# Down blocks as half-precision products, with routing and normalisation moved between engines

**Trace summary.** The page is one execution under the profiler, slowest core; times in us unless marked ns, Lnnn a source line. Parts: engine busy times, 40 slices in busy tenths (PEclk is TensorE's granted clock), DMA queues, the critical chain, the costliest instruction groups (busy, mean ns, idle before and its releaser), DMA issues.

```text
span 317.2 us, 7398 instructions
## 1 busy us (share of the span) xinstructions
PE 289.5 (91%) x2093; PEld 227.6 (72%) x2093; DVE 245.3 (77%) x945; ACT 161.6 (51%) x374; POOL 86.9 (27%) x191
## 2 busy tenths in 40 slices
PE   6893989999999999997999999997999999998690
PEld 4472767878878777876778777876778777886590
DVE  0478677888898888848899888858899888896553
ACT  2215274646556555645566555644566555655430
POOL 2002222133232323213232322223232322242211
PEclk9999899999999999999999999999999999999988
DMA  6211111020030303030030303030030301010101
GB/s 174 92 66 36 33 34 35 0 79 24 18 85 2 100 2 99 3 101 0 8 92 0 100 0 99 1 100 1 2 98 0 100 0 33 1 34 2 33 17 52
DMA packets 20669, 13.96 MB, mean 44 GB/s; under 512 B 1440, under 2 KB 18336, under 8 KB 20640
## 3 DMA queue, kind: packets, MB, share of 16 engines
q1 hardware_dynamic: 20208, 13.58, 14.6%
q10 hardware_dynamic: 432, 0.07, 0.1%
HBM read 9.45 MB, written 4.19 MB: 43 GB/s over the span
## 4 chain that ended last, share of the span: by engine, by line
PE 69%; DVE 11%; issue 8%; ACT 6%; POOL 3%; DMA 1%; POOLq 0%; DVEq 0%; SPq 0%; ACTq 0%
PE bank_y L726 20%; PE bank_h L718 16%; PE bank_o L767 11%; PE bank_s L746 9%; PE bank_a L733 4%; DVE g_sb L542 3%; ACT rootT L418 3%; PE bank_b L814 3%; PE bank_a L738 2%; DVE stats L570 2%; PE bank_b L738 2%; DMA xT<-XT 1%; PE bank_b L836 1%; ACT probsT L361 1%; DVE neg_max L558 1%
## 5 line engine op out<-in xcount | busy, mean ns | idle before, releaser
L726 PE MATMUL bank_y<-down_sb,r 128*128 128x128 f32 x768 | 105.0, 281 | 0.0
L726 PEld LDWEIGHTS bank_y<-down_sb,r 128*128 128x128 f32 x768 | 95.7, 193 | 12.1 <-issue 7.2
L718 PE MATMUL bank_h<-x1T,up_parts 128*128 128x512 f16 x288 | 78.2, 381 | 2.2 <-DVE g_sb L542 0.7
L373 ACT ACTIVATE r<-g_sb 128x512 f32<-128x512 f32 x96 | 60.2, 627 | 30.2 <-PE bank_y L726 23.3
L542 DVE SCALAR_TENSOR_TENSOR g_sb<-bank_h,rootT 128x512 f32<-128x512 f32 x64 | 42.1, 679 | 15.8 <-ACT rootT L418 15.3
L746 PE MATMUL bank_s<-xT,wT 128*128 128x512 f32 (+3 forms) x120 | 44.8, 458 | 3.6 <-ACT probsT L361 3.6
L767 PEld LDWEIGHTS bank_o<-vn,probsT 128*128 128x128 f32 x320 | 39.5, 198 | 8.2 <-issue 6.2
L767 PE MATMUL bank_o<-vn,probsT 128*128 128x128 f32 x320 | 40.0, 282 | 1.7 <-POOL vn L323 1.4
L361 ACT ACTIVATE probsT<-bank_s,shift 128x512 f32<-128x512 f32 (+3 forms) x60 | 31.9, 535 | 18.3 <-DVE shift L564 18.3
L718 PEld LDWEIGHTS bank_h<-x1T,up_parts 128*128 128x128 f16 x288 | 27.0, 99 | 18.9 <-DVE g_sb L542 5.8
L323 POOL TENSOR_TENSOR vn<-v_sb,prob_inv 128x512 f32<-128x512 f32 x15 | 16.3, 1088 | 84.5 <-DVE prob_inv L646 84.5
(11 more groups left out here) (112 smaller groups left out, 377.7 us busy)
## 6 DMA issues: line engine op xcount, KB each, us to landing
xT<-XT SPq DMA_DIRECT2D x16, 256.0 KB, 2.9
x_sb<-X SPq DMA_DIRECT2D x16, 256.0 KB, 3.2
out<-z_out SPq DMA_DIRECT2D x16, 256.0 KB, 2.3
up_sb<-up SPq DMA_DIRECT2D x1, 384.0 KB, 4.6
down_sb<-down SPq DMA_DIRECT2D x1, 384.0 KB, 5.4
wq_sb<-Wq SPq DMA_DIRECT2D x1, 64.0 KB, 2.2
wk_sb<-Wk SPq DMA_DIRECT2D x1, 64.0 KB, 2.3
bvr<-bv ACTq DMA_DIRECT2D x1, 64.0 KB, 3.3
```

Of the source, the lines that this page charges most:

```text
L373: act.activation(r2[b % 3][:], g_sb[b % 2][:], ACT.Square).then_inc(r2_set, 1)
L718: last = pe.matmul(bank_h[b % 2][:], up_parts[:, w, b], x1T[par][:, x], start=(n == 0), stop=(n == 2))
L726: last = pe.matmul(bank_y[:, t * E:(t + 1) * E], r2[b % 3][:, t * P:(t + 1) * P], down_sb[:, b], start=(b == 0 and t == 0), stop=(b == NB ...
```

**Old kernel.**

| | before |
|---|---|
| median of 3 runs | 319.32 us (318.94 to 319.77) |
| the profiled execution's own time | 319.07 us |
| its span in the profile | 317.2 us |
| TensorE busy (matmul) | 289.5 us, 91% |
| VectorE busy | 245.3 us, 77% |
| ScalarE busy | 161.6 us, 51% |
| GpSimd busy | 86.9 us, 27% |
| share of TensorE in the chain that ended last | 69% |

**Reference program.**

```python
# attention
q, k, v = X @ Wq.T + bq, X @ Wk.T + bk, X @ Wv.T + bv
scores = where(j > i, -inf, q @ k.T / sqrt(E))
x = layernorm(X + softmax(scores, axis=-2) @ v)
# experts
s = sigmoid(x @ gate_weight.T); biased = s + gate_bias
group_score = sum of the two largest of biased in each of two groups of four
masked = biased where the group is the better one, else 0
idx = the two largest of masked;  w = s[idx] / (sum + 1e-20) * 2.5
r2 = relu(x @ up[e].T) ** 2
routed = sum over e of w[e] * (r2 @ down[e].T)
shared = relu(x @ shared_up.T) ** 2 @ shared_down.T
out = layernorm(x + routed + shared)
```

**Modification.** The down weights are scaled and split into high and low half-precision parts once, at the start, as the up weights were. ScalarE squares each gated block twice: into `r2` in single precision and into the high part in half precision. GpSimd subtracts the two into the low part, and TensorE multiplies twelve pairs of 128x128 half-precision tiles per block. Adding the gate bias, the pair sums and the masking by group move from VectorE to GpSimd, the output's normalisation moves from VectorE to ScalarE. The order of the list of every engine is new, the loads of the first tokens are issued from another queue, and more warming matmuls run at the start.

```diff
+SPLIT = (0, 1, 2, 3, 4, 5)
+    NS = len(SPLIT)
+    NSLOT = 3 if NS % 3 == 0 else NS
+        down_parts = sb("down_parts", [P, 2, NS, E], F16)
+        r2_parts = [sb(f"r2_parts{i}", [P, 2, T], F16) for i in range(NSLOT)]
 # sync, scalar: loads
-            sp.dma_start(xT[0][:], XT[0]).then_inc(xT_in[0], 16)
+            act.dma_start(xT[0][:], XT[0]).then_inc(xT_in[0], 16)
+            sp.wait_ge(xT_in[0], 16)
             sp.dma_start(gate_sb[:], gateT).then_inc(ups_in, 16)
             sp.dma_start(up_sb[:], up).then_inc(ups_in, 16)
+            sp.dma_start(down_sb[:], down).then_inc(downs_in, 16)
 # gpsimd
+            def biased_scores(q):
+                pool.tensor_tensor(biased[:], score[:], gbias..., ALU.add)
+                pool.tensor_tensor(pair_sum[:, :, 0:3], fours[:, :, 0:3], fours[:, :, 1:4], ALU.add)
+                pool.tensor_tensor(pair_sum[:, :, 3:5], fours[:, :, 0:2], fours[:, :, 2:4], ALU.add)
+                pool.tensor_tensor(pair_sum[:, :, 5], fours[:, :, 0], fours[:, :, 3], ALU.add)
+            def keep_groups(q):
+                pool.tensor_tensor(masked..., fours, fours_mask, ALU.mult)
+            def low_part(q, b):
+                i = SPLIT.index(b)
+                after(pool, r2_set, NB, q.k, b + 1)
+                pool.tensor_tensor(r2_parts[i % NSLOT][:, LO], r2[b % 3][:], r2_parts[i % NSLOT][:, HI], ALU.subtract)\
+                    .then_inc(r2_lo, 1)
+            def step(k, A, B, C, D):
+                if D: low_part(D, 3)
+                if D: low_part(D, 4)
+                if C: routing_weight(C)
+                if D: low_part(D, 5)
+                if C: root_of_weight(C)
+                if C: low_part(C, 0)
+                if C: low_part(C, 1)
+                if D: z_rstd(D)
+                if C: low_part(C, 2)
+                if A and k != 0: scale_values(A)
+                if B: biased_scores(B)
+                if B: keep_groups(B)
+                if B: rank_differences(B)
+                if A: y_rstd(A)
 # scalar
+            def normalise_z(q):
+                after(act, z_scale, 4, q.k, 4)
+                after(act, stored[q.par], 16, q.half, 16)
+                for t in range(NT):
+                    last = act.activation(z_out[q.par][:, t, :], z_sb[:, t, :], ACT.Identity, bias=z_shift[:, t:t + 1],
+                                          scale=rstd[1][:, t:t + 1])
+                last.then_inc(z_set, 1)
+            def square(q, b):
+                after_gated(act, q, b)
+                after_r2_read(act, q, b - 3)
+                    act.activation(r2[b % 3][:], g_sb[b % 2][:], ACT.Square)
+                    after(act, down_done, NB, q.k, SPLIT[i - NSLOT] + 1 + (i - NSLOT) // NS * NB)
+                    act.activation(r2_parts[i % NSLOT][:, HI], g_sb[b % 2][:], ACT.Square).then_inc(r2_set, 1)
 # vector: the order of its list
+                if A: invert_sums(A)
+                if C: gated(C, 4)
+                if B: route_link(B, 0)
+                if B: route_link(B, 1)
+                if B: route_link(B, 4)
+                if B: route_link(B, 5)
+                if C: gated(C, 5)
+                if A: attended(A)
 # tensor
             def down_block(q, b):
-                after(pe, r2_set, NB, c, b + 1)
+                    after(pe, r2_lo, NS, q.k, i + 1)
                     for t in range(NT):
-                    last = pe.matmul(bank_y[:, t * E:(t + 1) * E], r2[b % 3][:, t * P:(t + 1) * P], down_sb[:, b], ...)
+                        for n, (w, r) in enumerate(PRODUCTS):
+                            last = pe.matmul(bank_y[:, t * E:(t + 1) * E], r2_parts[i % NSLOT][:, r, t * P:(t + 1) * P],
+                                             down_parts[:, w, i], ...)
+            def step(k, A, B, C, D):
+                if B: attend(B)
+                if A and k != 2: project(A)
+                if C: up_block(C, 0)
+                if A: values(A, 0)
+                if A: scores(A, 0)
+                if C: up_block(C, 1)
+                if A: scores(A, 1)
+                if D: down_block(D, 3)
+                if A: values(A, 1)
+                if D: down_block(D, 4)
+                if A: scores(A, 2)
+                if D: down_block(D, 5)
+                if B: turn_x1(B)
+                if C: up_block(C, 2)
+                if C: turn_root(C)
+                if C: up_block(C, 3)
+                if A: scores(A, 3)
+                if C: down_block(C, 0)
+                if C: up_block(C, 4)
+                if C: down_block(C, 1)
+                if B: gate_logits(B)
+                if C: up_block(C, 5)
+                if C: down_block(C, 2)
```

More of the change, by code:

```diff
@@ L12 @@
+from collections import namedtuple
 from contextlib import ExitStack
@@ L34 @@
 HI, LO = 0, 1
+Seq = namedtuple("Seq", "k ring par half")
+SPLIT = (0, 1, 2, 3, 4, 5)
 def layer_program(nc, X, XT, Wq, Wk, WvT, bq, bk, bv, gateT, gate_bias, up, down, out):
@@ L42, in layer_program @@
     SH = NB - 4
+    NS = len(SPLIT)
+    NSLOT = 3 if NS % 3 == 0 else NS
+    WHOLE = [b for b in range(NB) if b not in SPLIT]
     GROUP = NX // 2
@@ L184, in after_alone, with seq, is_one_of, score_bank @@
                 eng.wait_ge(signal, count)
-        def after_gated(eng, c, b):
+        def seq(turn, n):
+            return Seq(turn * 4 + n, n % 4, n % 2, turn * 2 + n // 2)
+        s = [seq(0, n) for n in range(SEQ)]
+        def is_one_of(q, *numbers):
+            return isinstance(q.k, int) and q.k in numbers
+        def score_bank(q, j):
+            return bank_h[j % 2] if j >= 2 and is_one_of(q, 0, 1) else bank_s[j % 2]
+        def up_bank(q, b):
+            return bank_s[b % 2] if b >= 4 and is_one_of(q, SEQ - 2, SEQ - 1) else bank_h[b % 2]
+        def after_gated(eng, q, b):
             if 0 <= b < SH:
-                after(eng, relu_set, SH, c, b + 1)
+                after(eng, relu_set, SH, q.k, b + 1)
             elif b >= SH:
-                after(eng, g_set, NB - SH, c, b - SH + 1)
+                after(eng, g_set, NB - SH, q.k, b - SH + 1)
             elif b < 0:
[L193 to L201, removed]
+                after(eng, g_set, NB - SH, q.k, b + 1)
+        def after_r2_read(eng, q, b):
+            if b % NB in SPLIT:
+                after(eng, r2_lo, NS, q.k, SPLIT.index(b % NB) + 1 + b // NB * NS)
+            else:
+                after(eng, down_done, NB, q.k, b + 1)
         def run(eng, step):
             for k in range(4):
-                step(k, k % 4, k // 2, "ABCD"[:k + 1])
+                step(k, *(s[k - n] if k >= n else None for n in range(4)))
             with eng.Fori(1, SEQ // 4) as turn:
                 for n in range(4):
-                    step(turn * 4 + n, n, turn * 2 + n // 2, "ABCD")
-            for n, k in enumerate(range(SEQ, SEQ + 3)):
-                step(k, k % 4, k // 2, "ABCD"[n + 1:])
+                    step(None, *(seq(turn, n - i) for i in range(4)))
+            for k in range(SEQ, SEQ + 3):
+                step(k, *(s[k - n] if k - n < SEQ else None for n in range(4)))
         block = ctx.enter_context(nc.Block())
@@ L226, in _, with load, store @@
             sp.dma_start(gbias[:], row(gate_bias).to_broadcast([P, NX])).then_inc(experts_in, 16)
-            sp.dma_start(down_sb[:], down).then_inc(experts_in, 16)
             sp.dma_start(x_sb[1][:], tokens(X, 1)).then_inc(x_in[1], 16)
[L230 to L245, removed]
-            for k in range(4):
[L248 to L253, removed]
+            def load(q):
+                after(sp, s_made, NT, q.k - 2, NT)
+                after(sp, v_made, 2, q.k - 2, 2)
+                sp.dma_start(xT[q.par][:], XT[bass.ds(q.k, 1)].rearrange("a p t -> (a p) t")).then_inc(xT_in[q.par], 16)
+                after(sp, y_set, 1, q.k - 2, 1)
+                sp.dma_start(x_sb[q.par][:], tokens(X, q.k)).then_inc(x_in[q.par], 16)
+            def store(q):
+                after(sp, z_set, 1, q.k, 1)
+                sp.dma_start(tokens(out, q.k), z_out[q.par][:]).then_inc(stored[q.par], 16)
+            for k in range(4):
+                if k >= 3:
+                    store(s[k - 3])
+                load(s[k + 2])
+            with sp.Fori(1, SEQ // 4 - 1) as turn:
+                for n in range(4):
+                    store(seq(turn, n - 3))
+                    load(seq(turn, n + 2))
+            for k in range(SEQ - 4, SEQ + 3):
+                store(s[k - 3])
+                if k + 2 < SEQ:
+                    load(s[k + 2])
             for par in range(2):
@@ L303, in root_of_weight, with token_scale @@
                 pool.tensor_tensor(root[:], newton[:], guess_weight[:], ALU.mult).then_inc(root_set, 1)
-            def token_scale(k, n, scale_set, per):
+            def token_scale(k, n, scale_set):
                 pool.tensor_tensor(var_eps[n][:], mean_var[n][:, :, 1], eps_ln[:], ALU.add).then_inc(scale_set, 1)
-                after(pool, scale_set, per, k, 1)
+                after(pool, scale_set, 2, k, 1)
```

(211 more changed lines are left out.)

457 lines of the change are left out of this document (135 added, 322 removed).

**Effect.** Run time went up by 4.6%.

The changed kernel takes 333.88 us (median; 332.61 to 335.04), against 319.13 us for the kernel before, measured beside it: a ratio of 1.046 with a 95% interval of 1.0416 to 1.0504. It is 14.8 us slower, where 17 us less was forecast.

What follows compares the result with a forecast made beforehand. TensorE was taken to bound the steady part; 1.2 us saved over some 14 steady sequences is 17 us, start and end costs cancelling: 319.3 - 17 = 302 us, between 289 and 318 us.

Steps and rivals of the forecast that it cites:

- a down block falls from 0.95 to about 0.70 us: On TensorE, twelve half-precision passes replace eight single-precision ones, loads mostly hidden; six blocks save 1.5 us per sequence.
- ScalarE rises to 15.0 us, GpSimd to 13.5 and VectorE falls to 12.8 us per sequence: Busy time after squares, output normalisation, subtractions and routing move; before: ScalarE 10.0, GpSimd 5.3, VectorE 15.0 us.
- 0.3 us of the 1.5 us saved would be lost in new waits: Steady part: squared blocks pass ScalarE, GpSimd and TensorE in strict order; the period still falls 1.2 us to 16.8.
- splitting the down weights and the longer last chain cost about 1 us and the earlier input load gives 1 us back: Outside the steady part: about 1 us added for splitting and last chain, about 1 us returned by earlier input load.
- the strongest way to a slower kernel: Unhidden loads leave TensorE at 17.3 us, GpSimd's queue delays blocks 0.7 us or more: about 328 us; slower, chance 0.14.

**Why the prediction was wrong.**

The main cause of the measured outcome (333.9 us, 14.8 slower, where 302 was forecast) is the subtraction that splits the squared blocks, at the places in GpSimd's list where it stands. With the subtractions of blocks 3 to 5 alone cut from 512 to 8 columns, the kernel took 317.4 us in place of 333.9, and the period fell from 18.06 to 17.2 us; with those of blocks 0 to 2 cut instead, it stayed at 333.9 us and 18.07.

*That a down block falls from 0.95 to about 0.70 us, so that six save 1.5 us and TensorE, still the bound, needs 15.9 us per sequence.* The block held: the chain shows 0.67 us for the twelve passes, as for the three passes of 512 columns in an up block, so the weight loads are hidden. The half-precision loads of the down blocks take 98 ns each in the trace and the single-precision ones 192. The Trainium skill's page "TensorE: Matmul & The Clock Gate", in the section "Weight-path perf modes — Fast Weight Load (FWL) and DoubleRow", says that a load of 128 weights that are not fp32 takes a faster path; the two durations agree. The rest did not hold. In the changed kernel TensorE is busy for 16.9 us per sequence of 18.06 and is no longer the bound: its share of the chain that ended last fell from 69% to 17%. With the subtractions and ScalarE's second squares cut to 8 columns it was busy for 16.05 us, and with single-precision down blocks in the new order for 17.28, so by these rows about 1.2 us was to be had and not 1.5.

*That ScalarE rises to 15.0 us, GpSimd to 13.5 and VectorE falls to 12.8 us per sequence.* ScalarE came to 14.3 and GpSimd to 13.5, the latter with some luck, as a subtraction took 1.17 us and not 1.04. The four output normalisations on ScalarE took 488 ns each, 1.95 us and not 1.2. VectorE came to 15.3: with single-precision down blocks in the new order it had 13.9, so what the moves take from it was counted 1 us too high, and the other 1.4 us came with the subtractions, as longer instructions. The normalisation of y took 2.6 us per sequence in place of 1.1.

*That 0.3 us of the 1.5 us saved would be lost in new waits.* This is the step that failed: the period came to 18.06 us in place of 16.8, longer than the 17.7 us (mean) of the kernel before, which the forecast had taken as 18.0. It summed each engine's busy time and added a margin, where the period is set by rings of waits: chains from an instruction through the ordered lists of several engines back to the same instruction of the next sequence. Three lengths were found, each behind the one before, and all above the forecast:

- 18.06 us, through VectorE's list. VectorE's normalisation of y from SBUF to SBUF stands still while GpSimd subtracts (1.17 us a block): of its 64 instructions 29 took 0.9 to 1.2 us in place of 0.34, and each of these ended 0.08 to 0.09 us after the end of a subtraction. With y kept in PSUM and nothing else changed, the four instructions took 1.35 us beside the same subtraction, and the time fell from 333.9 to 327.0 us and the period to 17.64. The Trainium skill's page "SBUF — State Buffer", in the section "Who interferes with whom", says that VectorE and GpSimd share a pair of SBUF ports, that a VectorE instruction such as `tensor_scalar` in its two-port mode takes it, and that whoever comes second blocks until the other's instruction is done; the trace agrees for VectorE as the second, with the 29 ends named above.
- 17.64 us, through GpSimd's list. With y in PSUM 47% of the chain that ended last lies on GpSimd, and its list runs from the statistics of y through subtractions, routing weight, root, statistics of z to the scaled values of the next attention, 11.7 us of work in 12.5. Each subtraction there is a link of the ring, though GpSimd is busy for only 13.4 us of the period. That this list sets the 17.64 us is read from the trace and was not tested by itself; cutting the subtractions of blocks 3 to 5, which lie in both rings, gave 17.2.
- 17.2 us, with the subtractions cut to almost nothing. The chain then passes through the routing, the root weights and ScalarE's squares. Cutting ScalarE's second squares as well brought 16.6 us, at 306.8 us in all (one run), with TensorE busy for 16.05 of it and so close to its own limit. Against single-precision down blocks in the same order (17.41 us, TensorE busy throughout), half precision with its subtractions nearly free gains 0.2 us of the period, and nothing of the time (317.0 against 315.2 us).

*That splitting the down weights and the longer last chain cost about 1 us and the earlier input load gives 1 us back.* This term was too small as well. The start took 2.0 us more, though with single-precision down blocks in the new order the first output's sum came 0.9 us earlier than before the change. Between the sums of the 13th and the 16th output the changed kernel took 6.8 us more, and 0.8 after the last; those 0.8 also stand with single-precision down blocks (8.3 us from the last sum to the end) and so are no cost of the half precision. With no other sequence to fill the gaps, every block passes ScalarE, GpSimd and TensorE one after the other, and TensorE waited up to 4 us for a subtraction. With single-precision down blocks in the new order the stretch between the 13th and 16th sum was 37.9 us, as before the change. Cutting the subtractions of blocks 3 to 5 gave 40.8 in place of 44.7, cutting all six 40.3, and ScalarE's second squares with them 38.1; with y in PSUM it stayed at 45.0, so the held normalisation is not what lengthens the drain.

*That the strongest way to a slower kernel was unhidden weight loads together with GpSimd's queue delaying the blocks by 0.7 us, at 328 us.* Its second half named the right engine, and its time is near the measured one, but by luck: the loads were hidden, and that GpSimd holds VectorE's instructions was not among the rivals.

The rest of the change did no harm: with single-precision down blocks kept, the new order and the moved routing and normalisation took 315.2 us, a ratio of 0.988 to the kernel before. Its period of 17.41 us is that of most sequences before the change (17.35 to 17.5); what it gained is that two long periods of 19.3 to 19.4 us are gone.

Not settled: what y in PSUM and fewer or later subtractions would give together, and whether another place in GpSimd's list would avoid both of the first two rings. Neither was tried.

**What to carry to other kernels.**

When the limiting engine is relieved, follow one unit of work through every ordered list until it meets itself again, and compare that length with the time to be freed; busy shares of 66 to 77% on the other engines of the changed kernel did not show that such a chain was already the limit. Before elementwise work is given to GpSimd, look at what VectorE does from SBUF to SBUF at that moment; here a PSUM operand for VectorE, with nothing moved, gave back 6.9 of the 14.8 us lost. Price the drain by itself: a change that cost 0.34 us per sequence in the steady part cost 6.8 us over the last three outputs.

**What the runs showed of the hardware.**

- A VectorE `tensor_scalar` from SBUF to SBUF was held by GpSimd's `tensor_tensor` subtraction of 1167 ns: a 128x128 one took 342 ns alone, and 0.9 to 1.2 us where a subtraction was running as it came, ending 0.08 to 0.09 us after it; the mean was 715 ns. Even a 128x4 `tensor_scalar` went from 159 to 394 ns. With y read from PSUM, the normalisation took 402 ns per instruction beside the same subtractions, four of them 1.35 us in all.
- GpSimd's 128x512 subtraction took 1.17 us and its 128x8 one 0.20 us. ScalarE's 128x128 normalisation took 488 ns per instruction, against 344 ns on VectorE.
- In the kernel before, VectorE stood still for 3.0 to 3.1 us twice, four sequences apart, after a sum into `y_sb`, and two of the twelve periods were 19.3 to 19.4 us against 17.35 to 17.5. After the change the steady periods are 17.9 to 18.1 us and no such pause is there. Its cause was not tested. Without the two pauses the steady part of the kernel before would have been about 4 us shorter, and the loss there about 8 us in place of 4.1.
